# An SSM layer and two gated-MLP stages on one core: VectorE's work re-ordered in the last loop, tail and weight splitting with it

## The chip, the core and the metric

One core of a Trainium2 chip runs the whole program in one launch. The metric is the device time of that launch in microseconds, the median of several runs; lower is better. A measurement of this kernel tells some 0.2% from no change.

## What is computed

The input `x` is 16 sequences of 256 tokens with 128 channels. Four sub-layers each do `x = x + layernorm(f(layernorm(x)))`. The diff lies in the last two:

```python
# f = a selective state-space layer (L1_attn)
xn = _layernorm(x, ln_g, ln_b)
x_ssm, z = jnp.split(xn @ W_in, 2, axis=-1)
x_ssm = silu(causal_depthwise_conv(x_ssm, conv_w, conv_b))
dt = softplus(x_ssm @ dt_w + dt_b);  Bm = x_ssm @ B_w;  Cm = x_ssm @ C_w
# scan over time: h = h*exp(dt*A) + (dt*x)*B ; y = sum(h*C)
y = (_ssm_scan(x_ssm, dt, Bm, Cm, A) + x_ssm * D_param) * silu(z)
return x + y @ W_out

# f = a gated MLP with ternary weights (L1_ffn), hidden width 512
h = silu((x @ w1) * w1_s) * ((x @ w2) * w2_s)
h = gelu((h @ h1) * h1_s)
h = gelu((h @ h2) * h2_s)
return (h @ w3) * w3_s
```

The first two sub-layers (windowed attention; attention and experts) fill the first half of the time and are untouched.

## The kernel before, in words

Every engine runs its own hand-written list of instructions in order; semaphores join the lists. Nothing reorders them: an instruction that waits holds up all that stands behind it on its engine.

The last part is a loop `step_c(n)`, n = 0 to 15, written out on each engine. Step n carries the state-space layer of sequence n and, pipelined into it, parts of its neighbours: input of n+2, step size of n+1, output of n-1 and n-2. The state-space layer cuts time into chunks of 8; `decay_products(n)` (seven VectorE multiplies, L1313) and `terms(n, 0)`, `terms(n, 1)` are its inner sums.

Behind it run the MLP blocks b = 0 to 7, each of two sequences (512 tokens). Block b is *entering* in step 2b+4, *middle* in 2b+5, *ending* in 2b+6, *leaving* in 2b+7. So even steps from 4 have an entering and an ending block, odd steps from 5 a middle and a leaving one. Blocks 6 and 7 (`LAST` is 7) are handled in `last_step()` and `tail()`, after the loop.

The stages of a block, in order:
- `tokens_in(b)` (VectorE, statistics of the block's tokens, L108/L111), waits for GpSimd's `stored` of its second sequence; in step n that is `stored(n-3)`, which GpSimd runs in step n-1. Then `input_scale(b)` (GpSimd), `tokens_normed(b)` (VectorE), `tokens_turned(b)` (TensorE, L1632), `tokens_low(b)` (VectorE).
- for m = 0 to 3: `gate_and_up(b,m)` (TensorE, six products), `gated(b,m)` (ScalarE), `raised(b,m)` (VectorE, L1449), `high0(b,m)` (ScalarE), `low0(b,m)` (VectorE, L1457). A number is kept as a high and a low part, so that three fast products stand for one of full precision.
- `hidden(b,0,m)` (TensorE, twelve products), `hidden1(b,m)` (ScalarE: gelu into `raw[m % 2]`, L926, then the high part, L927), `low1(b,m)` (VectorE, the low part, L1461). `hidden1(b,2)` writes `raw0` again and so waits for `low1(b,0)`; `hidden1(b,3)` for `low1(b,1)`.
- `hidden(b,1,m)` (TensorE), which first wants all four `low1`; `hidden2(b,m)` (ScalarE, L932); `last_product(b)` (TensorE), `scaled(b)`, `tokens_out(b)`, `output_normed(b)` (VectorE) with `output_scale(b)` (GpSimd) between the last two, `added(b)` (GpSimd).

Of the state-space layer: `conv_input(t)` (VectorE, L1303) writes the scaled input that `turned_input(t)` (TensorE, L1632) turns; `statistics(t)` (VectorE) feeds GpSimd's `scales(t)` (L567 to L572); behind these GpSimd runs `skips`, `stored`, `products` (L559, L560; waits for ScalarE's `in_and_out`, L803). `states(t)` (VectorE, L1402 to L1404), `turned_states(t)` (TensorE, L1998), `states_out(t)` (ScalarE, L873), `from_states(t)` (TensorE, L1922), `gated(t)` (VectorE), `projected(t)` (TensorE, L1656), `residual(t)` (VectorE, L1413), `c_ln2.stats` (VectorE), `rstd_and_shift(t)` (GpSimd, L123 to L126), `output_norm(t)` (ScalarE, L132), `stored(t)` (GpSimd, L596).

The MLP's ten weight tiles are split in the loop's first steps: ScalarE makes the high half (`weight_heads`, L898), GpSimd the low one (`low_parts`, L542), both at the end of their steps. `low0(0,0)` in step 4 waits for all ten low halves (they go over memory that it writes), `high0(0,0)` for six.

## Time and profile before

| | |
|---|---|
| median of 3 runs | 998.78 us (997.71 to 999.11) |
| profiled execution | 998.78 us, of which the span 997.0 us |
| mean granted TensorE clock | 0.866 |
| TensorE / weight load | 849.1 / 692.8 us busy |
| VectorE | 677.9 us |
| ScalarE | 565.0 us |
| GpSimd | 446.3 us |

The loop `step_c` begins near 498 us, its odd-even pairs with both MLP parts near 595 us, `last_step` near 890 us and `tail` near 922 us. In a timeline row the first two numbers are start and length in us; "xN" merges N instructions; in square brackets stands how long the engine had been idle and whose work ended that. L numbers are lines of the kernel before.

### The profile page before, as it was taken

The page shows a single profiled execution, that of the slowest core. Times are in us where ns is not written, and L with a number is a line of the kernel's source. Part 1 is how long each engine was busy: PE and PEld are TensorE (multiplying, and loading weights), DVE is VectorE, ACT ScalarE, POOL GpSimd, SP SyncE. Part 2 cuts the span into 40 slices and gives each one's busy share as a digit, 9 for nine tenths or more (in the row PEclk, how much of TensorE's full clock was granted, in tenths as well). Part 3 has the DMA queues.
Part 4 walks back from the last instruction along what each step waited for, and adds up shares of the span by engine and source line. Part 5 has one row for each costly group of instructions (what it writes and reads, how often), then busy time and mean ns, then how long its engine had stood idle before and what let it go on. Part 6 is the DMA issues. An engine that isn't in the chain of part 4 may idle for free.

```text
span 997.0 us, 21501 instructions
## 1 busy us (share of the span) xinstructions
PE 849.1 (85%) x8256; PEld 692.8 (69%) x8256; DVE 677.9 (68%) x1989; ACT 565.0 (57%) x1066; POOL 446.3 (45%) x771
## 2 busy tenths in 40 slices
PE   4887845789999999988766779999999999879995
PEld 4777744668888888867544647877778686767774
DVE  3987863757878788753279957678696868764431
ACT  3553532346667676555566737675867758444541
POOL 1765762323545455345368833435363533340200
PEclk9877875559989898977877769999999999989998
DMA  8300002000000000000000000000000000000000
GB/s 281 99 24 12 24 22 62 26 1 2 2 2 3 1 3 2 2 2 1 0 1 1 1 0 1 1 1 12 1 12 1 12 1 1 11 11 1 12 1 21
DMA packets 22149, 16.76 MB, mean 17 GB/s; under 512 B 2576, under 2 KB 20376, under 8 KB 21792
## 3 DMA queue, kind: packets, MB, share of 16 engines
q1 hardware_dynamic: 21040, 14.77, 4.8%
q8 instruction: 65, 1.06, 0.5%
q10 hardware_dynamic: 1008, 0.63, 0.2%
q14 instruction: 36, 0.29, 0.1%
HBM read 11.20 MB, written 4.19 MB: 15 GB/s over the span
## 4 chain that ended last, share of the span: by engine, by line
PE 60%; DVE 19%; ACT 10%; issue 7%; POOL 3%; DMA 1%; ACTq 0%; POOLq 0%; SPq 0%; DVEq 0%
PE ps L1637 12%; PE ps L1639 8%; PE ps L1638 8%; PE ps L1716 7%; PE ps L1650 6%; PE ps L2063 3%; PE ps L1709 2%; DVE wall L1313 2%; PE ps L1632 2%; DVE vbd L1069 2%; PE ps L1656 2%; PE ps L1938 1%; PE ps L1992 1%; PE ps L1740 1%; DVE a_ln_st L108 1%
## 5 line engine op out<-in xcount | busy, mean ns | idle before, releaser
L1637 PE MATMUL ps<-h_h,wh_h 128*128 128x512 f32 x256 | 109.3, 427 | 16.8 <-ACT h_h L927 8.9
L1638 PE MATMUL ps<-h_h,wh_l 128*128 128x512 f32 x256 | 103.2, 403 | 0.0
L1639 PE MATMUL ps<-h_l,wh_h 128*128 128x512 f32 x256 | 102.9, 402 | 0.0
L1716 PE MATMUL ps<-w_e,he 128*128 128x128 f32 x512 | 88.0, 312 | 3.2 <-ACT he L723 2.9
L723 ACT ACTIVATE he<-ps,pp 128x256 f32<-128x256 f32 x128 | 59.7, 471 | 44.7 <-PE ps L1639 40.4
L1716 PEld LDWEIGHTS ps<-w_e,he 128*128 128x128 f32 x512 | 78.1, 224 | 5.4 <-ACT he L723 4.7
L582 POOL TENSOR_TENSOR term<-term 128x224 f32<-128x224 f32 (+2 forms) x48 | 36.8, 768 | 89.9 <-DVE term L1344 87.4
L1650 PEld LDWEIGHTS ps<-mov,hbd 32*128 32x128 f32 x2048 | 76.2, 227 | 0.0
L1650 PE MATMUL ps<-mov,hbd 32*128 32x32 f32 (+1 forms) x2048 | 75.2, 303 | 0.0
L1637 PEld LDWEIGHTS ps<-h_h,wh_h 128*128 128x128 f32 x256 | 49.9, 195 | 31.0 <-ACT h_h L927 9.9
L117 POOL TENSOR_TENSOR b_ln_ve<-b_ln_mv,eps 128x2 f32<-128x2 f32 x64 | 13.1, 204 | 112.2 <-DVE b_ln_mv L111 112.2
L1313 DVE TENSOR_TENSOR wall<-dec,wall 128x224 f32<-128x224 f32 (+6 forms) x112 | 50.3, 449 | 13.6 <-ACT dec L863 10.3
L1449 DVE SCALAR_TENSOR_TENSOR raw<-ps,pp,gate 128x512 f32<-128x512 f32 x32 | 23.8, 749 | 52.0 <-ACT gate L909 51.8
L1639 PEld LDWEIGHTS ps<-h_l,wh_h 128*128 128x128 f32 x256 | 50.0, 195 | 11.4
L1638 PEld LDWEIGHTS ps<-h_h,wh_l 128*128 128x128 f32 x256 | 50.1, 196 | 9.8
L697 ACT ACTIVATE tau<-ps 128x768 f32<-128x768 f32 x32 | 24.2, 809 | 56.3 <-PE ps L1650 56.3
L1637 PE MATMUL ps<-hTh,we_h 128*128 128x256 f32 x128 | 53.7, 420 | 0.0
L118 POOL TENSOR_TENSOR b_ln_rs<-b_ln_ve,half 128x2 f32<-128x2 f32 x64 | 45.9, 718 | 5.0
L926 ACT ACTIVATE raw<-ps,pp 128x512 f32<-128x512 f32 x32 | 21.9, 685 | 41.8 <-PE ps L1639 41.8
L1709 PE MATMUL ps<-hotTb,negsel 8*128 8x256 bf16 x128 | 37.8, 295 | 8.9 <-ACT he L723 6.9
L1638 PE MATMUL ps<-hTh,we_l 128*128 128x256 f32 x128 | 39.1, 306 | 0.0
L1637 PEld LDWEIGHTS ps<-hTh,we_h 128*128 128x128 f32 x128 | 25.9, 203 | 18.9 <-issue 7.6
(292 smaller groups left out, 2527.0 us busy)
## 6 DMA issues: line engine op xcount, KB each, us to landing
x<-in_x SPq DMA_DIRECT2D x16, 128.0 KB
w_h<-in_w_h SPq DMA_DIRECT2D x2, 1024.0 KB, 7.8
x<-x SPq DMA_DIRECT2D x16, 128.0 KB, 1.8
xB<-x SPq DMA_DIRECT2D x32, 64.0 KB
out_x<-xB SPq DMA_DIRECT2D x32, 64.0 KB
w_m<-in_w_m SPq DMA_DIRECT2D x3, 256.0 KB, 5.3
xB<-in_w_e SPq DMA_DIRECT2D x1, 512.0 KB
w_e<-in_w_e SPq DMA_DIRECT2D x1, 512.0 KB
```

Source lines behind the costliest of these rows:

```text
L118: pool.tensor_tensor(self.rs[l][:, :], self.ve[l][:, :], half[:, 0:self.k], ALU.pow).then_inc(self.rstd_ready, 1)
L582: chain.link(pool.tensor_tensor(y[:, :, j:CH], y[:, :, j:CH], wide[:, HALF - 1 - j, :, j:CH], ALU.add))
L697: act.activation(tau[l][:, 2 * k:2 * k + 2, :], ps[:, 4 * l + 2 * k:4 * l + 2 * k + 2, 0:NBLK * SPAN], ACT.Sigmoid, scale=ATT_SCALE).then_ ...
L723: act.activation(he[e % 2][:, :], ps[:, HE + e % 2, 0:NT], ACT.Gelu, bias=vec("b1", e)).then_inc(he_ready, 1)
L1313: ins = dve.tensor_tensor(wall[l][:, :, CH - 1 - j, j:CH], dec[l][:, 0, :, j:CH], wall[l][:, :, CH - j, j - 1:CH - 1], ALU.mult)
L1637: pe.matmul(dst, a_h, b_h, start=start, stop=True, skip_group_check=True)
L1638: pe.matmul(dst, a_l, b_h, start=False, stop=True, skip_group_check=True)
L1639: return pe.matmul(dst, a_h, b_l, start=False, stop=True, skip_group_check=True)
L1650: return pe.matmul(dst, hbd[l][heads(g), j, :, :].rearrange("p h s -> p (h s)"), mov[l][heads(g), BLK * j:BLK * j + w], start=False, stop= ...
L1709: pe.matmul(bk, negsel[:, e, :], hotTb[q % 2][:, :], start=True, stop=True, skip_group_check=True)
L1716: last = pe.matmul(ps[:, ACC, P * c:P * c + P], he[e % 2][:, P * c:P * c + P], w_e2[:, e, :], start=False, stop=True, skip_group_check=True)
L2063: last = pe.matmul(ps[:, last_bank(b), P * c:P * c + P], src[:, k, P * c:P * c + P], w_m3[:, k, :], start=(k == 0), stop=(k == HID - 1))
```

## The change

No computation is added or removed; five lists are re-ordered:
1. The ten weight tiles are split two per step in steps 0 to 4, instead of 2, 3, 3, 2 in steps 0 to 3.
2. VectorE's `tokens_in` goes to the front of even steps, ahead of `conv_input` and of the ending block's `low1(.,2)`, `low1(.,3)`.
3. In odd steps `low1(.,0)` and `low1(.,1)` go to the very end, and `output_normed` from behind `states` to ahead of `carried`.
4. In `last_step` TensorE runs `from_states(15)` ahead of `hidden(5,1,0)`, and VectorE its two `low1` behind `gated(15)`.
5. In `tail` GpSimd starts with `output_scale(5)`, and VectorE with `tokens_out(5)` and `output_normed(5)`.

```diff
-        def split_in_step(n):
-            edges = (0, 2, 5, 8, 10)
-            return edges[n:n + 2] if n < 4 else (0, 0)
...
 # GpSimd, step_c
-                for i in range(*split_in_step(n)):
-                    low_parts(i)
+                if n < 5:
+                    low_parts(2 * n)
+                    low_parts(2 * n + 1)
 # GpSimd, tail
                 chain.clear()
+                output_scale(LAST - 2)
                 c_ln2.rstd_and_shift(pool, chain, eps, half, minus, (NB - 1) % 4, NB)
                 stored(NB - 1)
                 input_scale(LAST)
-                output_scale(LAST - 2)
 # ScalarE, weight_heads and step_c
-                for hi, lo, w in last_weights[slice(*split_in_step(n))]:
+                for hi, lo, w in last_weights[2 * n:2 * n + 2]:
...
-                weight_heads(n)
+                if n < 5:
+                    weight_heads(n)
 # VectorE, step_c
+                if entering is not None:
+                    tokens_in(entering)
                 if have(2) and middle is None:
                     conv_input(n + 2)
...
                     low1(ending, 3)
-                if entering is not None:
-                    tokens_in(entering)
...
                     terms(n, 1)
-                if middle is not None:
-                    low1(middle, 0)
...
                     weighted_input(n + 1)
-                if middle is not None:
-                    low1(middle, 1)
+                if leaving is not None:
+                    output_normed(leaving)
...
                     states(n)
-                if leaving is not None:
-                    output_normed(leaving)
...
                     low0(entering, 0)
+                if middle is not None:
+                    low1(middle, 0)
+                    low1(middle, 1)
 # VectorE, last_step (b is 5, c is 6)
-                low1(b, 2)
-                low1(b, 3)
                 tokens_in(c)
                 from_states(NB - 1)
                 add_sums(NB - 1)
                 gated(NB - 1)
+                low1(b, 2)
+                low1(b, 3)
                 tokens_normed(c)
 # VectorE, tail (b is 6, c is 7)
+                tokens_out(b - 1)
+                output_normed(b - 1)
                 tokens_in(c)
-                tokens_out(b - 1)
                 low1(b, 0)
                 tokens_normed(c)
                 low1(b, 1)
-                output_normed(b - 1)
 # TensorE, last_step
+                from_states(NB - 1)
                 hidden(b, 1, 0)
-                from_states(NB - 1)
                 projected(NB - 1)
```

The first place is VectorE at the seam of step 9 and step 10. `L55 ISA` clears the chain's semaphore and begins step 10; `hc` is the end of `states`, `c_ln1` is `statistics(13)`, `c_xq` `conv_input(12)`, `d_ln1` `tokens_in(3)`, `h1_l` a `low1`, `d_y` `output_normed(1)`. Before:

```order
L1404 TENSOR_TENSOR hc0<-hd,ps 128x16x16
L140 TENSOR_SCALAR d_y<-d_y,d_ln2_mv0,d_ln2_rs0 128x128 x4
L108 BN_STATS c_ln1_st3<-xB 128x6 x2
L111 BN_AGGR c_ln1_mv3<-c_ln1_st3 128x2 x2
L108 BN_STATS c_ln2_st2<-c_r2 128x6 x2
L111 BN_AGGR c_ln2_mv2<-c_ln2_st2 128x2 x2
L55 ISA
L1303 TENSOR_SCALAR c_xq0<-xB,c_ln1_mv2,c_rs2 128x128 x2
L1461 TENSOR_TENSOR h1_l<-raw0,h1_h 128x512
L1461 TENSOR_TENSOR h1_l<-raw1,h1_h 128x512
L108 BN_STATS d_ln1_st0<-xB 128x6 x4
L111 BN_AGGR d_ln1_mv0<-d_ln1_st0 128x2 x4
```

And in the changed kernel, VectorE at the same seam:

```order
L1401 TENSOR_TENSOR hc0<-hd,ps 128x16x16
L108 BN_STATS c_ln1_st3<-xB 128x6 x2
L111 BN_AGGR c_ln1_mv3<-c_ln1_st3 128x2 x2
L108 BN_STATS c_ln2_st2<-c_r2 128x6 x2
L111 BN_AGGR c_ln2_mv2<-c_ln2_st2 128x2 x2
L1458 TENSOR_TENSOR h1_l<-raw0,h1_h 128x512
L1458 TENSOR_TENSOR h1_l<-raw1,h1_h 128x512
L55 ISA
L108 BN_STATS d_ln1_st0<-xB 128x6 x4
L111 BN_AGGR d_ln1_mv0<-d_ln1_st0 128x2 x4
L1300 TENSOR_SCALAR c_xq0<-xB,c_ln1_mv2,c_rs2 128x128 x2
```

`tokens_in` now stands ahead of `conv_input`, two `low1` have come to the end of step 9, and `output_normed` has left its place behind `states`.

The second place is GpSimd at the end of step 4: `xB` is `stored(2)`, `prod0` `products(6)`, `wh_l` the weights' low halves, `c_ln2` the next step's `rstd_and_shift(3)`. Before:

```order
L596 TENSOR_TENSOR xB<-xB,c_r2 128x256
L559 TENSOR_TENSOR prod0<-bcT0 128x256
L560 TENSOR_TENSOR prod0<-bcT0 128x128
L55 ISA
L123 TENSOR_TENSOR c_ln2_ve3<-c_ln2_mv3,eps 128x2
```

And in the changed kernel, GpSimd at the same place:

```order
L591 TENSOR_TENSOR xB<-xB,c_r2 128x256
L554 TENSOR_TENSOR prod0<-bcT0 128x256
L555 TENSOR_TENSOR prod0<-bcT0 128x128
L537 TENSOR_TENSOR wh_l<-w_h2,wh_h 128x512 x2
L55 ISA
L123 TENSOR_TENSOR c_ln2_ve3<-c_ln2_mv3,eps 128x2
```

The last two low halves now stand behind `products(6)`.

The third place is GpSimd in `tail`: `c_ln2_*3` is `rstd_and_shift(15)`, `xB<-xB,c_r3` `stored(15)`, `d_ln1` `input_scale(7)`, `d_ln2` `output_scale(5)`. Before:

```order
L123 TENSOR_TENSOR c_ln2_ve3<-c_ln2_mv3,eps 128x2
L124 TENSOR_TENSOR c_ln2_rs3<-c_ln2_ve3,half 128x2
L125 TENSOR_TENSOR c_ln2_nm3<-c_ln2_mv3,c_ln2_rs3 128x2
L126 TENSOR_TENSOR c_ln2_nm3<-c_ln2_nm3,minus 128x2
L596 TENSOR_TENSOR xB<-xB,c_r3 128x256
L117 TENSOR_TENSOR d_ln1_ve0<-d_ln1_mv0,eps 128x4
L118 TENSOR_TENSOR d_ln1_rs0<-d_ln1_ve0,half 128x4
L117 TENSOR_TENSOR d_ln2_ve0<-d_ln2_mv0,eps 128x4
L118 TENSOR_TENSOR d_ln2_rs0<-d_ln2_ve0,half 128x4
```

And in the changed kernel, GpSimd in `tail`:

```order
L117 TENSOR_TENSOR d_ln2_ve0<-d_ln2_mv0,eps 128x4
L118 TENSOR_TENSOR d_ln2_rs0<-d_ln2_ve0,half 128x4
L123 TENSOR_TENSOR c_ln2_ve3<-c_ln2_mv3,eps 128x2
L124 TENSOR_TENSOR c_ln2_rs3<-c_ln2_ve3,half 128x2
L125 TENSOR_TENSOR c_ln2_nm3<-c_ln2_mv3,c_ln2_rs3 128x2
L126 TENSOR_TENSOR c_ln2_nm3<-c_ln2_nm3,minus 128x2
L591 TENSOR_TENSOR xB<-xB,c_r3 128x256
```

The scale of block 5's output has gone ahead of sequence 15's normalisation and store.

## Rows read from the trace of the kernel before

**Rows 1.** The page's first part: busy us, share of the span, instructions, per engine.

```profile
PE 849.1 (85%) x8256; PEld 692.8 (69%) x8256; DVE 677.9 (68%) x1989; ACT 565.0 (57%) x1066; POOL 446.3 (45%) x771
```

**Rows 2.** Waits of TensorE, 500 to 1000 us: us in total, times, longest.

```profile
PE ps L1998 <- DVE hc L1404: 12.0, 5, 3.1
PE ps L1637 <- ACT h_h L927: 8.9, 5, 1.8
```

**Rows 3.** Timeline of VectorE: decay_products of steps 1, 3, 4 and 5.

```profile
516.94 5.26 DVE L1313 TENSOR_TENSOR wall<-dec,wall 128x224 f32<-128x224 f32 x7 [0.26 <-ACT dec L863]
...
549.67 5.79 DVE L1313 TENSOR_TENSOR wall<-dec,wall 128x224 f32<-128x224 f32 x7
...
567.80 4.19 DVE L1313 TENSOR_TENSOR wall<-dec,wall 128x224 f32<-128x224 f32 x7
...
603.54 2.29 DVE L1313 TENSOR_TENSOR wall<-dec,wall 128x224 f32<-128x224 f32 x7 [1.53 <-ACT dec L863]
```

**Rows 4.** Timeline of ScalarE and GpSimd: step 2's three weight halves.

```profile
549.33 1.66 ACT L898 ACTIVATE wh_h<-w_h 128x512 fp32r<-128x512 f32 x3
...
550.84 3.98 POOL L542 TENSOR_TENSOR wh_l<-w_h,wh_h 128x512 fp32r<-128x512 f32 x3
```

**Rows 5.** Timeline of VectorE: conv_input(6) and tokens_in(0) at the start of step 4.

```profile
565.41 1.23 DVE L1303 TENSOR_SCALAR c_xq<-xB,c_ln_mv,c_rs 128x128 f32<-128x128 f32 x2
566.60 0.87 DVE L108 BATCH_NORM_STATS2 d_ln_st<-xB 128x6 f32<-128x128 f32 x4
```

**Rows 6.** Timeline of all engines, from step 4 to step 5.

```profile
592.48 0.68 DVE L1457 TENSOR_TENSOR h_l<-raw,h_h 128x512 fp32r<-128x512 f32 x1
...
595.08 0.69 ACT L909 ACTIVATE gate<-ps,pp 128x512 f32<-128x512 f32 x1 [3.29 <-PE ps L1639]
...
596.52 1.17 POOL L559 TENSOR_TENSOR prod<-bcT 128x256 f32<-128x256 f32 x1 [8.17 <-ACT bcT L803]
...
596.86 0.65 PE L1637 MATMUL ps<-d_xh,wm_h 128*128 128x512 f32 x1
...
597.66 0.46 POOL L560 TENSOR_TENSOR prod<-bcT 128x128 f32<-128x128 f32 x1
```

**Rows 7.** Timeline of all engines, from step 9 to step 10.

```profile
725.59 0.61 PE L1656 MATMUL ps<-w_out,c_ya 128*128 128x128 f32 x4
...
729.75 0.48 DVE L108 BATCH_NORM_STATS2 c_ln_st<-xB 128x6 f32<-128x128 f32 x2
...
731.09 0.57 DVE L1303 TENSOR_SCALAR c_xq<-xB,c_ln_mv,c_rs 128x128 f32<-128x128 f32 x2
...
731.29 0.58 ACT L873 ACTIVATE hcT<-ps 128x512 f32<-128x512 f32 x1
731.58 1.28 DVE L1461 TENSOR_TENSOR h_l<-raw,h_h 128x512 fp32r<-128x512 f32 x2
...
732.92 0.50 PE L1637 MATMUL ps<-h_h,wh_h 128*128 128x512 f32 x1
...
734.62 0.87 DVE L108 BATCH_NORM_STATS2 d_ln_st<-xB 128x6 f32<-128x128 f32 x4 [1.76 <-POOL xB L596]
```

**Rows 8.** Stretches after a wait of TensorE: length, PE busy, granted clock, DMA, GB/s.

```profile
893.30:898.00 4.70, 4.64 (x15) 0.64 0.21 56
...
929.80:933.20 3.40, 3.40 (x17) 1.00 0.02 5
```

**Rows 9.** Timeline of TensorE in last_step: its first hidden product and projected(15).

```profile
893.36 0.50 PE L1637 MATMUL ps<-h_h,wh_h 128*128 128x512 f32 x1 [3.18 <-DVE h_l L1461]
...
900.47 0.74 PE L1656 MATMUL ps<-w_out,c_ya 128*128 128x128 f32 x4 [1.67 <-DVE c_ya L1359]
```

**Rows 10.** Timeline of all engines at the start of tail.

```profile
921.71 0.69 DVE L1468 TENSOR_TENSOR d_y<-ps,w_s 128x512 f32<-128x512 f32 x1 [0.23 <-PE ps L2063]
922.30 0.20 POOL L123 TENSOR_TENSOR c_ln_ve<-c_ln_mv,eps 128x2 f32<-128x2 f32 x1
...
929.79 0.63 PE L1632 MATMUL ps<-ident,d_xn 128*128 128x128 f32 x4 [2.48 <-DVE d_xn L140]
```

## The prediction, made before the changed kernel ran

> **What bounds the kernel now.** I read the page's busy times first: TensorE is busy 85% of the span, no other engine over 68% [rows 1]. So a change of order pays only where TensorE stands still, and costs wherever it makes TensorE stand. TensorE's own waits in the second half of the span say where that is [rows 2]: 12.0 us for VectorE's `hc` in five places (once in each of the steps 0 to 4), 8.9 us for ScalarE's `h_h` in five (once per odd step, 5 to 13). For VectorE it hardly waits in the steps from 5 to 14. Steps 0 to 4 are VectorE's, steps 5 to 15 TensorE's, and the tail a chain through all engines. Then I followed, in the timeline, the few rows around each place that the diff moves. The profiled execution took 998.78 us, of which 997.0 are the span; it is itself the median of the three, so the sum is added to 998.78.
>
> **1. Ten weight halves, 2,3,3,2 per step, become 2,2,2,2,2.** GpSimd's three `L542` of step 2 take 3.98 us [rows 4] and run beside VectorE's seven `L1313`, which then take 5.79 us; beside two of them they take 5.26 or 4.19, beside none 2.29 [rows 3]. VectorE sets the pace here, so two steps with one half fewer gain between 2 x 0.5 (5.79 against 5.26) and 2 x 1.6 (5.79 against 4.19). The `L542` that goes is 1.3 us of which VectorE loses about half or more; I take 2 x 1.0 = **2.0 us gained**. On the same rows the Trainium skill has a rule ("SBUF — State Buffer", "Who interferes with whom"): the port pair that VectorE and GpSimd share is an exclusive lock, and the loser blocks for the whole instruction. By it each half would cost VectorE its full 1.3 us, and the gain would be 2.6 instead of 2.0; the 5.79 us beside three halves is less than 2.29 + 3.98 = 6.27, so the trace bears it out only in part.
>
> The fifth pair now stands at the end of step 4, and this is new on the path. VectorE's last instruction of step 4, `low0(0,0)` at 592.48, waits for all ten halves (`m_low` 10); they have long been done today. Now: ScalarE makes the two high halves only after `gated(0,2)`, 595.08 + 0.69 = 595.8 [rows 6], and three of them take 1.66 [rows 4], so two bring 596.9. On GpSimd the two low halves stand behind `products(6)`, which waits for ScalarE's `in_and_out(6)` of step 5: today it starts at 596.52 and ends at 598.12 [rows 6], then 1.1 later, 599.3. Two halves at 1.3 each: 601.9. VectorE can't go on until then, and behind `low0(0,0)` (0.7) it has queued `raised(0,2)` (0.75), for which TensorE's `gate_and_up(0,3)` waits: 603.3 instead of 596.86 [rows 6], **6.4 us**. Nothing covers it: TensorE has 1.4 us of other work there and it is in front of the wait. After so long a gap TensorE's clock will be at the lower level, and the gate product and `from_states(4)` right behind are on the chain that the next waits follow: **1.6 us** more, the price of one fall of the clock (below), or 0.
>
> **2. `tokens_in` first in even steps.** It waits for `stored(n-3)` on GpSimd. Step 4: `conv_input` ran 565.41 to 566.64 while that store ended, and `tokens_in` followed at 566.60 [rows 5]. Swapped, 1.2 us of VectorE's work leaves the wait and goes behind it, on VectorE's path: **1.2 us**.
>
> In steps 6, 8, 10, 12 it is worse, and the odd step before matters too. Take 9 to 10 [rows 7]. In step 9 `low1(2,0)` and `low1(2,1)` leave the middle and `output_normed` goes from behind `states` to ahead of `carried`. VectorE gets ahead, but `residual` needs TensorE's `L1656`, 725.59 + 0.61 = 726.2, so it gains only 0.5 there; with the 1.1 us of `output_normed` gone from behind `states`, `statistics(13)` (729.75) comes 1.5 earlier, at 728.25. From its start to the start of `tokens_in` (734.62) GpSimd's chain (scales, skip, store) takes 4.87 us: 733.1. `tokens_in` itself takes 1.2, so `conv_input`, at 731.09 today, starts at 734.3 and ends at 734.9. TensorE, in order, comes to `turned_input(12)` at about 731.4 and stands there till 734.95. Behind it: `from_states(9)`, and `hidden(2,1,0)`, which wants `low1(2,3)`: VectorE's two `low1` now end at 734.9 + 1.28 = 736.15. `hidden` starts at 736.15 instead of 732.92 [rows 7]: **3.2 us**. In step 5 no block is leaving, so `statistics(9)` gains only 0.5; from the same chain 3.6. Together 3.6 + 3 x 3.2 = **13.2 us**.
>
> The delay of ScalarE that comes with it is inside this: `hidden1(2,2)` reuses `raw0` and so waits for `low1(2,0)`, which now ends at about 730.4, some 5.5 us after that activation starts today; two times 1.3 us and then the state copy `L873` put that at 733.0 instead of 731.29. TensorE needs it at 735.3, so it costs nothing as long as TensorE waits for `conv_input`; without that wait it would cost 1.5.
>
> Clock. TensorE stood 3.18 us before 893.36, and the next 4.7 us ran at a granted clock of 0.64 on average [rows 8]: twelve products in 4.6 us instead of 3.0. After 2.48 us before 929.79 it stayed at 1.00 [rows 8]. The new gap is 3.5 us, nearer to the first: **4 x 1.6 = 6.4 us** (0 to 6.4; the even step has no later wait to swallow it).
>
> Step 14 has no `conv_input`, and its store came early; only ScalarE's delay is left: `hidden1(4,3)` is 0.8 later, and so is `from_states(13)`: **0.8 us**.
>
> **3. The last step.** Today TensorE stands 3.18 us before `hidden(5,1,0)` and 1.67 before `projected(15)` [rows 9], both with the lower clock behind. With `from_states(15)` first and the last `low1` behind `gated(15)`, the state copy comes at 893.5 (low1(5,0) ends 890.3, two ScalarE pairs at 1.3, the copy 0.6), `from_states` ends 894.5, VectorE needs 1.5 for its three operations and 1.3 for two `low1`: `hidden(5,1,0)` at 897.4 instead of 893.36, 4.0 later and slow as today. But then `projected` no longer waits and `hidden(5,1,1)` runs at full clock: 905.4 for today's 905.5. **-0.1 us** (-1.7 to +1.6 by the clock).
>
> **4. The tail.** GpSimd starts with `output_scale(5)`. Its statistics come from `tokens_out(5)` behind `scaled(5)`, 921.71 + 0.69 [rows 10], + 1.25 = 923.7; it takes 1.3, so `rstd_and_shift(15)`, which starts at 922.30 today [rows 10], starts at 925.0. In series behind it: ScalarE's `output_norm(15)`, `stored(15)`, `tokens_in(7)`, `input_scale(7)`, `tokens_normed(7)`: TensorE turns the tokens at 932.1 instead of 929.79 [rows 10]: **2.35 us**. Its gap grows from 2.48 to 4.8 us, so that by the rows above the clock falls: **1.6 us**. Everything behind is TensorE's.
>
> Sum: -2.0 + 6.4 + 1.6 + 1.2 + 13.2 + 6.4 + 0.8 - 0.1 + 2.35 + 1.6 = 31.7 us; 998.8 + 31.7 = **1030.5 us**, slower by 3.2%.
>
> **Rivals.**
> (a) The clock holds in the new gaps. For it: 1.00 after 2.48 us. Against: 3.18 us. 31.7 less 6.4, 1.6 and 1.6 is 22.1: 1020.9 us. Chance 0.16.
> (b) TensorE doesn't stand at `turned_input`, because the store is done by then. It would have to land at 729.9, and with it `statistics` at 725, before `L1656` is out; against it is exactly that row. Then ScalarE's 1.5 us per pair decides: 31.7 - 13.2 - 6.4 + 6 = 18.1, 1017 us. Chance 0.06.
> (c) The ten halves are in time (if GpSimd could take the last two before `products(6)`); against it is their order. 31.7 - 8.0 = 23.7, 1022.5 us. Chance 0.06.
> (d) Not slower: VectorE is the bound in the pairs after all, and what it no longer idles before `low1` (1.1 us) and some 0.4 us that TensorE waits for it come off each of six odd steps, 9 us, while `tokens_in` only fills the idle 1.76 us that stood before it [rows 7]. With the clock whole: -9 - 2.0 + 6.4 + 1.2 - 0.1 + 2.35 = -1.2, 997.6 us. It decides once the wait for the store is not longer than VectorE's other work, some 1.3 us of `low1`. Against: TensorE hardly waits for VectorE in the pairs. Chance 0.04.
> (e) The clock also falls at the 1.8 us waits of the odd steps of [rows 2] (8.9 in five), 1.6 us each: 3 to 5 more falls are 1035 to 1038.5. Chance 0.08.
>
> **How the numbers follow.** The sum as it stands has 0.60. The range goes from (b) with the larger gain of part 1, 1016, to the sum with two or three more falls of the clock and the smaller gain, 1039. A measurement tells 0.2%, 2 us, from no change here. Faster 0.02 and same 0.02 are (d); slower 0.96 is all the rest.
>
> **What would show it.** In the new profile: TensorE's waits have `L1632 <- c_xq` four times at about 3.5 us; VectorE's `low0(0,0)` has a wait of some 9 us for GpSimd's weight half; ScalarE's `h_h`/`raw` of odd steps come in two pairs close together some 5.5 us later; the gap before the tail's token turn is near 4.8 us; the granted clock of `hidden(.,1,0)` in steps 6 to 12 is near 0.64. I am wrong if pairs of steps still take 55 us, or if TensorE's waits there are for something else.

## The result, and the profile after the change

| | before | after |
|---|---|---|
| median | 998.25 us (989.50 to 999.11) | 1038.95 us (1035.55 to 1040.91) |
| profiled execution / span | 998.78 / 997.0 us | 1045.45 / 1043.7 us |
| mean granted TensorE clock | 0.866 | 0.846 |
| TensorE busy | 849.1 us | 868.4 us |

The ratio is 1.0424, 95% interval 1.0361 to 1.049: slower by 4.2%, 42 us on 998.8. Forecast were 1030.5 us (3.2%) with a range up to 1039; 1.0424 x 998.78 is 1041. The sign was right, the size 10.6 us too small, and the range ended 2 us too low. (Its terms, added again, give 31.45 us; the text has 31.7.)

Two things of the measurement belong beside this. The 0.2% named ahead is too fine: in these rounds the kernel before ran from 989.42 us, at a granted clock of 0.877, to 1001.49 us, at 0.858 (one slow execution of 1007.88 us left out), and the intervals below are 0.25% to 0.65% wide each way. And the profiled execution of after is the longest of its five, 6.5 us above the median of the other four. The stretches read from it add up to 46.7 us, not 42.

The page's first part, after [answers to rows 1]:

```profile
PE 868.4 (83%) x8256; PEld 709.5 (68%) x8256; DVE 681.3 (65%) x1989; ACT 565.0 (54%) x1066; POOL 449.4 (43%) x771
```

The same 8256 matmuls keep TensorE busy 19.3 us longer, and it stands idle 27.4 us longer (1043.7 - 868.4 against 997.0 - 849.1). The granted clock is lower in the same measure: busy time times mean clock is 735.3 before and 734.7 after, and between 734.0 and 741.5 in all fourteen kernels here with these 8256 matmuls. So about 19 of the 46.7 us between the two profiles are clock and 27 are standing still. The prediction had 9.6 us of clock and 21.9 of the rest: most of the miss is clock.

TensorE's waits of after, from 480 us on [answers to rows 2] (engine, line, waited for: us in total, times, longest):

```profile
PE ps L1628 <- DVE c_xq L1300: 25.5, 6, 5.7
PE ps L1633 <- DVE raw L1446: 13.4, 9, 6.5
PE ps L1994 <- DVE hc L1401: 11.9, 6, 3.0
PE ps L1633 <- ACT h_h L923: 8.9, 5, 1.8
PE ps L1628 <- DVE d_xn L140: 6.0, 1, 6.0
PE ps L1918 <- ACT hcT L869: 5.6, 2, 4.3
```

Line numbers of after are 4 or 5 lower than before, VectorE's 3 lower. In the first row TensorE waits at `turned_input` for `conv_input` (`c_xq`). Its 5.7 stands in the profile of before too, at 505.58, and is the only such wait there. New are 3.53 us in step 4 and 4.05 to 4.08 us in each of the steps 6, 8, 10 and 12. The 6.5 in the second row is `gate_and_up(0,3)`, the 6.0 the token turn of the tail, the 4.3 `from_states(15)`. Apart from the 3.53 in step 4 these are the places that the prediction named.

Where the profiled time came in, by the start of the same TensorE instruction in both traces, with the prediction's terms for the same stretch:

| up to | before | after | added | predicted |
|---|---|---|---|---|
| `pairs(0,0)` (code not touched) | 498.00 | 500.21 | 2.2 | 0 |
| `gate_and_up(0,3)`, step 5 | 596.86 | 602.94 | 3.9 | 5.6 |
| the same of step 7 | 651.48 | 667.24 | 9.7 | 6.8 |
| step 9 | 707.35 | 729.22 | 6.1 | 4.8 |
| step 11 | 761.93 | 790.22 | 6.4 | 4.8 |
| step 13 | 816.55 | 851.47 | 6.6 | 4.8 |
| step 15 | 869.10 | 907.69 | 3.7 | 0.8 |
| `gate_and_up(6,3)`, last step | 916.45 | 958.06 | 3.0 | -0.1 |
| token turn of the tail | 929.79 | 974.87 | 3.5 | 2.35 |
| end | 997.0 | 1043.7 | 1.6 | 1.6 |

Single profiles differ by some us also where the code is the same, as the first line shows, so lines of 1 us prove nothing alone. But in seven of the eight stretches behind step 5 more was added than predicted, by 1.1 to 3.1 us; up to step 5 it was less. The places are the foreseen ones. What was too cheap, or left out of the sum, is mostly the clock in and around them.

The stretch up to step 5 has three parts. Steps 2 and 3 are shorter: from `turned_states` of step 1 to that of step 3 before takes 33.25 us (531.03 to 564.28) and after 31.37; 2.0 less was said. Step 4 takes 20.58 instead of 18.09 us; 1.2 more was said. And from there to the gate product, `gate_and_up(0,3)`, it is 17.74 instead of 14.49; 6.4 more was said. The last difference is small because before ran that part at a granted clock of 0.50 in its profile, and after at 0.80. The kernel best below, which has no such wait, needs 11.49 us at 0.86, 6.2 less than after. So the wait costs about what was said, and half of it is hidden by the low clock in the profile of before.

**From step 4 to 5** [rows 6]. Timeline of after, all engines:

```profile
595.86 1.14 ACT L894 ACTIVATE wh_h<-w_h 128x512 fp32r<-128x512 f32 x2
...
597.76 0.68 POOL L554 TENSOR_TENSOR prod<-bcT 128x256 f32<-128x256 f32 x1 [6.66 <-ACT bcT L799]
598.82 2.49 POOL L537 TENSOR_TENSOR wh_l<-w_h,wh_h 128x512 fp32r<-128x512 f32 x2
...
601.34 0.69 DVE L1454 TENSOR_TENSOR h_l<-raw,h_h 128x512 fp32r<-128x512 f32 x1 [7.32 <-POOL wh_l L537]
602.94 0.79 PE L1633 MATMUL ps<-d_xh,wm_h 128*128 128x512 f32 x1 [6.50 <-DVE raw L1446]
```

The chain is the one foreseen: ScalarE's halves, GpSimd's halves behind `products(6)`, `low0(0,0)` after 7.32 us (said: some 9), `gate_and_up(0,3)` at 602.94 (said: 603.3, on the trace of before, which is 2.2 us earlier when the loop begins).

**From step 9 to 10** [rows 7]. Timeline of after; the gates at 729.22 and 707.35 put it 21.87 behind before:

```profile
750.11 0.48 DVE L108 BATCH_NORM_STATS2 c_ln_st<-xB 128x6 f32<-128x128 f32 x2
751.43 1.26 DVE L1458 TENSOR_TENSOR h_l<-raw,h_h 128x512 fp32r<-128x512 f32 x2
...
751.43 0.71 POOL L564 TENSOR_TENSOR c_ve<-c_ve,eps 128x2 f32<-128x2 f32 x1
752.22 1.35 POOL L565 TENSOR_TENSOR c_rs<-c_ve,half 128x4 f32<-128x4 f32 x1
754.76 0.72 POOL L591 TENSOR_TENSOR xB<-xB,c_r 128x256 f32<-128x256 f32 x1
...
755.51 0.88 DVE L108 BATCH_NORM_STATS2 d_ln_st<-xB 128x6 f32<-128x128 f32 x4 [2.82 <-POOL xB L591]
756.72 0.57 DVE L1300 TENSOR_SCALAR c_xq<-xB,c_ln_mv,c_rs 128x128 f32<-128x128 f32 x2
757.44 0.66 PE L1628 MATMUL ps<-ident,c_xq 128*128 128x128 f32 x2 [4.08 <-DVE c_xq L1300]
```

`statistics(13)` starts at 750.11 - 21.87 = 728.24; 728.25 was said. From there to `tokens_in` are 5.40 us; 4.87 was said. The difference is in GpSimd's two rows: `L564` 0.71 instead of 0.19, `L565` 1.35 instead of 1.02, while VectorE runs the moved `low1` (`L1458`, 1.26 us from 751.43). In a_undo_low1 (below), where no `low1` stands there, the two rows are short again, the chain takes 4.56 us (746.85 to 751.41), and TensorE waits 3.23 us at `turned_input` of step 10. Timeline of GpSimd in a_undo_low1:

```profile
748.17 0.20 POOL L564 TENSOR_TENSOR c_ve<-c_ve,eps 128x2 f32<-128x2 f32 x1
748.45 1.02 POOL L565 TENSOR_TENSOR c_rs<-c_ve,half 128x4 f32<-128x4 f32 x1
```

In after VectorE waits 2.82 us for the store, and TensorE 4.08 for `conv_input`.

Stretches of after behind a wait, against [rows 8] (length, PE busy, PE load, VectorE, ScalarE, GpSimd busy, granted clock, DMA, GB/s):

```profile
602.94:606.95 4.01, 4.01 (x15) 3.43 (x16) 0.55 (x1) 1.05 (x2) 0.59 (x1) 0.59 0.00 0
743.78:746.80 3.02, 3.02 (x13) 2.53 (x14) 3.02 (x7) 2.20 (x5) 2.63 (x6) 1.00 0.02 5
757.44:764.23 6.79, 6.79 (x23) 5.85 (x24) 6.22 (x14) 6.27 (x14) 5.97 (x9) 0.57 0.10 27
866.00:870.60 4.60, 4.60 (x14) 3.71 (x15) 4.10 (x8) 2.19 (x5) 4.13 (x8) 0.66 0.00 0
938.11:943.60 5.49, 5.49 (x13) 4.33 (x14) 0.98 (x4) 0.00 (x0) 0.00 (x0) 0.50 0.02 3
```

The third row is `turned_input`, `from_states` and `hidden(2,1,0)` of step 10: 6.79 us at a mean of 0.57, that is mostly at 1.2 GHz. Work that would take 0.57 x 6.79 = 3.9 us at 2.4 GHz takes 6.8: the fall costs 2.9 us, not 1.6. The second and fourth row are `hidden(.,0,2)` behind the same 1.78 us wait for `h_h`: once at full clock in 3.0 us, once in 4.5. It is slow in three of five odd steps of after (618.99, 681.77, 866.00) and was in one of five before.

### The profile page after: what moved, and what is told of

Same layout as the page of the kernel before. It is cut to its first block, busy times and chain, and to the rows that moved or that the text cites. A ratio compares the mean times of both kernels' runs of the same rounds, so it can differ in the third digit from the quotient of the medians.

```text
span 1043.7 us, 21501 instructions
## 1 busy us (share of the span) xinstructions
PE 868.4 (83%) x8256; PEld 709.5 (68%) x8256; DVE 681.3 (65%) x1989; ACT 565.0 (54%) x1066; POOL 449.4 (43%) x771
## 4 chain that ended last, share of the span: by engine, by line
PE 62%; DVE 17%; ACT 9%; POOL 6%; issue 5%; DMA 1%; ACTq 0%; POOLq 0%; SPq 0%; DVEq 0%
PE ps L1633 12%; PE ps L1634 8%; PE ps L1635 8%; PE ps L1712 6%; PE ps L1646 6%; PE ps L2059 3%; PE ps L1705 2%; PE ps L1628 2%; PE ps L1652 2%; PE ps L1934 2%; PE ps L1918 2%; DVE vbd L1066 2%; DVE wall L1310 1%; PE ps L1736 1%; ACT L852 1%
## 5 line engine op out<-in xcount | busy, mean ns | idle before, releaser
L1633 PE MATMUL ps<-h_h,wh_h 128*128 128x512 f32 x256 | 114.9, 449 | 16.4 <-ACT h_h L923 8.9
L1634 PE MATMUL ps<-h_h,wh_l 128*128 128x512 f32 x256 | 107.8, 421 | 0.0
L1635 PE MATMUL ps<-h_l,wh_h 128*128 128x512 f32 x256 | 107.3, 419 | 0.0
L1633 PEld LDWEIGHTS ps<-h_h,wh_h 128*128 128x128 f32 x256 | 53.3, 208 | 31.6 <-ACT h_h L923 9.9
L117 POOL TENSOR_TENSOR b_ln_ve<-b_ln_mv,eps 128x2 f32<-128x2 f32 x64 | 13.2, 206 | 112.1 <-DVE b_ln_mv L111 112.1
L1635 PEld LDWEIGHTS ps<-h_l,wh_h 128*128 128x128 f32 x256 | 52.8, 206 | 12.6
L1634 PEld LDWEIGHTS ps<-h_h,wh_l 128*128 128x128 f32 x256 | 53.3, 208 | 10.7
L1310 DVE TENSOR_TENSOR wall<-dec,wall 128x224 f32<-128x224 f32 (+6 forms) x112 | 48.2, 431 | 14.8 <-ACT dec L859 11.4
L928 ACT ACTIVATE hid<-ps,pp 128x512 f32<-128x512 f32 x20 | 13.7, 687 | 54.8 <-PE ps L1635 54.7
L1338 DVE TENSOR_TENSOR term<-wall,ps 128x512 f32<-128x512 f32 (+1 forms) x28 | 21.3, 760 | 30.9 <-PE ps L1988 30.7
```

Source lines behind the costliest of these rows:

```text
L1310: ins = dve.tensor_tensor(wall[l][:, :, CH - 1 - j, j:CH], dec[l][:, 0, :, j:CH], wall[l][:, :, CH - j, j - 1:CH - 1], ALU.mult)
L1633: pe.matmul(dst, a_h, b_h, start=start, stop=True, skip_group_check=True)
L1634: pe.matmul(dst, a_l, b_h, start=False, stop=True, skip_group_check=True)
L1635: return pe.matmul(dst, a_h, b_l, start=False, stop=True, skip_group_check=True)
```

## Experiments

Ratios are against runs of the kernel before on the same chip, and 0.001 of a ratio is 1 us. Medians of different experiments come from different chips, so experiments are compared by their ratios. A pair is the time from `gate_and_up(.,3)` of one odd step to that of the next. "b_" kernels are before with one thing changed, "a_" and "c_after" kernels are after with one thing changed.

**Which parts cost.**

b_tokens_in, part 2 of the change alone:

```diff
 # VectorE, step_c
+                if entering is not None:
+                    tokens_in(entering)
                 if have(2) and middle is None:
                     conv_input(n + 2)
...
                     low1(ending, 3)
-                if entering is not None:
-                    tokens_in(entering)
```

> The kernel before with part 2 alone (tokens_in first in even steps). Theory S (the wait for the store): conv_input of steps 6, 8, 10 and 12 stands behind a wait for GpSimd's store; the store is not earlier here than today (734.6 in the pair 9 to 10), so hidden(.,1,0) starts some 5 us later, and the clock falls in the gap, 1.6 to 2.6 us more: 4 x 7, and 1.2 in step 4 and 0.4 in step 14: +29 us, 1028. Rival W (the work itself): only the 1.25 us of tokens_in come ahead of TensorE's next input, six times: +7 us, 1006.

Measured 1029.08 us, ratio 1.0293 (1.0262 to 1.0325). This one move by itself costs as much as two thirds of the whole change. The 29 us are what theory S said.

b_low1, `low1(.,0)` and `low1(.,1)` at the end of the odd steps alone:

```diff
-                if middle is not None:
-                    low1(middle, 0)
...
-                if middle is not None:
-                    low1(middle, 1)
...
                 if entering is not None:
                     low0(entering, 0)
+                if middle is not None:
+                    low1(middle, 0)
+                    low1(middle, 1)
```

> The kernel before with the two low1 of odd steps at the end, and nothing else. Theory S: ScalarE's second pair of hidden1 starts some 5 us later, the state copy 1.5 us later, and TensorE waits that long in from_states of the next step; six times, +9 us (1007), up to +17 if the clock falls in these short gaps. TensorE's wait for c_xq stays near zero. Rival W: this is the part that holds TensorE up, through raw0, and it costs most of the 40: +25 or more.

Measured 1029.56 us, 1.0283 (1.0233 to 1.0333): 28 us, where theory S allowed 17 and rival W began at 25. By size the rival was right. ScalarE's row in b_low1's timeline shows the delay:

```profile
672.45 0.67 ACT L926 ACTIVATE raw<-ps,pp 128x512 f32<-128x512 f32 x1
673.15 0.63 ACT L927 ACTIVATE h_h<-raw 128x512 fp32r<-128x512 f32 x1
683.43 0.69 ACT L926 ACTIVATE raw<-ps,pp 128x512 f32<-128x512 f32 x1 [8.60 <-DVE h_l L1461]
...
685.92 0.58 ACT L873 ACTIVATE hcT<-ps 128x512 f32<-128x512 f32 x1
```

`hidden1(.,2)` stands 8.60 us for `low1(.,0)`, the state copy comes late, and TensorE waits 1.02 us for `conv_input` and then 1.55 for the copy. The same kernel by stretches: `hidden(.,0,2)`, and then `from_states` with `hidden(.,1,0)`:

```profile
672.60:677.05 4.45, 4.45 (x13) 3.60 (x14) 2.47 (x4) 2.19 (x5) 3.07 (x6) 0.66 0.00 0
686.55:693.33 6.78, 6.78 (x21) 5.72 (x22) 5.92 (x18) 6.74 (x15) 5.22 (x9) 0.54 0.02 6
```

The pair from step 7 takes 61.3 us (gates at 658.06 and 719.35) instead of 54.6, what before needs for the pair from step 9 (707.35 to 761.93). Of these 6.7 us 2.6 are waits; for the other 4.1 the low clock is enough: 6.78 x 0.46 = 3.1 and 4.45 x 0.34 = 1.5. `hidden(.,0,2)` is slow in all five odd steps of this kernel. The path is the one of theory S, with a wait for `conv_input` that it had denied and a clock that it had priced too low.

a_undo_tokens_in, after with part 2 put back:

```diff
-                if entering is not None:
-                    tokens_in(entering)
                 if have(2) and middle is None:
                     conv_input(n + 2)
...
                     low1(ending, 3)
+                if entering is not None:
+                    tokens_in(entering)
```

> The changed kernel with tokens_in back behind conv_input and low1 (part 2 undone). Theory S: the waits for c_xq go, from_states waits 1.5 us for ScalarE's state copy instead: 6.3 less 1.5 per pair, four pairs, and 1.2 in step 4: 20 us less, 1019. Rival W: 1.25 us per even step: 7 us less, 1032.

Measured 1026.14 us, 1.0274 (1.0233 to 1.0315): 15 us less than after, between the two (20 and 7).

a_undo_low1, after with the two `low1` put back:

```diff
+                if middle is not None:
+                    low1(middle, 0)
...
+                if middle is not None:
+                    low1(middle, 1)
...
-                if middle is not None:
-                    low1(middle, 0)
-                    low1(middle, 1)
```

> After, with low1(middle,0) and low1(middle,1) put back into the middle of the odd steps (output_normed stays where the change put it). Theory overlap (the delay of ScalarE that the moved low1 causes lies inside the wait for conv_input, so moving them costs next to nothing once tokens_in stands first; the 28 us of b_low1 alone are no term of the sum): TensorE's wait at turned_input becomes about 5 us instead of 4.07, the wait for hcT goes, ratio 1.036 to 1.044, within 5 us of after. Rival (the two parts add up, each with its own wait): 20 us or more less than after, ratio about 1.02.

Measured 1037.71 us, 1.0439 (1.0396 to 1.0481): nothing comes back. Alone, part 2 and the two `low1` cost 29 and 28 us; together not 57, since taking one of them out of after gives 15 and 0. The prediction's claim that ScalarE's delay lies inside the wait for `conv_input` holds. The size of the wait missed: in steps 6 to 12 it is 3.23, 5.37, 3.23 and 3.26 us, where about 5 was expected each time. So two things changed and made up for each other: the waits got shorter, and `hidden(.,0,2)` is slow in four of five odd steps, in after in three.

a_early_store, after with GpSimd's store moved ahead of the scales and the skip:

```diff
 # GpSimd, step_c
+                if have(-2):
+                    stored(n - 2)
                 if have(4):
                     scales(n + 4)
                 if have(0):
                     skips(n)
-                if have(-2):
-                    stored(n - 2)
```

> The changed kernel, with one thing more: GpSimd runs stored(n-2) ahead of scales(n+4) and skips(n), so that the store is done some 6 us earlier; VectorE's order is that of the changed kernel. Theory S: VectorE no longer waits before tokens_in; TensorE's wait before turned_input falls from 4.07 to about 1.2 us and the clock holds in these gaps: 3.2 to 5.8 us less per pair, 4 pairs: 1016 to 1026 against 1039. Rival W: VectorE has the same work in the same order, so no more than 2 us change.

Measured 1022.84 us, 1.024 (1.0202 to 1.0278). The wait at `turned_input` falls from 4.07 to 1.33 us (626.34, 684.24, 743.33, 800.96), and 18 us of the 42 go by the ratios. So what `tokens_in` waits for is GpSimd's chain up to the store. The 1.33 us that stay are VectorE's own work: in step 10 the two `low1` (740.08), `tokens_in` (741.27) and `conv_input` (742.47) follow each other without a gap. The clock was expected to hold behind this shorter wait and does not: in step 10 `hidden(2,1,0)` begins with products of 0.77 and 0.63 us, at full clock 0.50 and 0.40.

b_split, the weight halves alone:

```diff
-            edges = (0, 2, 5, 8, 10)
-            return edges[n:n + 2] if n < 4 else (0, 0)
+            edges = (0, 2, 4, 6, 8, 10)
+            return edges[n:n + 2] if n < 5 else (0, 0)
```

> Before with part 1 of the change alone (weight halves 2,2,2,2,2 over steps 0 to 4). By the prediction: 2.0 us gained in steps 2 and 3, low0(0,0) waits some 9 us for GpSimd's last half, gate_and_up(0,3) 6.4 us late, and 0 to 1.6 us for one fall of the clock: +4.4 to +6, ratio 1.0045 to 1.006. A rival, that the later waits of the steps 5 to 15 absorb the delay: 0 to +1. Another, that this one gap alone starts a long stretch of low clock in the pairs of steps: +10 or more.

Measured 1004.22 us, 1.0084 (1.0059 to 1.0109): 8.4 us, where 6 were predicted with the clock. The wait of `gate_and_up(0,3)` is 6.49 us, and from `turned_states` of step 1 to that of step 3 it is 31.34 us, 1.9 less than before: the gain of part 1 is there.

b_last_step, the last step alone:

```diff
 # VectorE, last_step
-                low1(b, 2)
-                low1(b, 3)
                 tokens_in(c)
                 from_states(NB - 1)
                 add_sums(NB - 1)
                 gated(NB - 1)
+                low1(b, 2)
+                low1(b, 3)
 # TensorE, last_step
-                hidden(b, 1, 0)
                 from_states(NB - 1)
+                hidden(b, 1, 0)
```

> Before with the change of the last step alone (VectorE's two low1 behind gated(15), TensorE's from_states(15) ahead of hidden(5,1,0)). The prediction: hidden(5,1,0) 4.0 us later, hidden(5,1,1) at full clock, -0.1 in all (-1.7 to +1.6). Rival, from the trace of after, where TensorE stood 4.33 us for hcT, then 2.79 for the low halves and was slow in both: hcT is late there because ScalarE is late, which is part of this step alone: +2 to +4.

Measured 996.26 us, 1.0018 (0.9988 to 1.0049), not told from no change, and so in accord with the -0.1. Its `from_states(15)` waits 1.09 us and `hidden(5,1,0)` 2.92. But this is not the case that was predicted: `low1(5,0)` and `low1(5,1)` are not late here, and `hidden(5,1,0)` comes 1.9 us later than before instead of 4.0. In after, where they are late, the stretch adds 3.0 us.

b_tail, the tail alone:

```diff
 # GpSimd, tail
+                output_scale(LAST - 2)
                 c_ln2.rstd_and_shift(pool, chain, eps, half, minus, (NB - 1) % 4, NB)
                 stored(NB - 1)
                 input_scale(LAST)
-                output_scale(LAST - 2)
 # VectorE, tail
+                tokens_out(b - 1)
+                output_normed(b - 1)
                 tokens_in(c)
-                tokens_out(b - 1)
                 low1(b, 0)
                 tokens_normed(c)
                 low1(b, 1)
-                output_normed(b - 1)
```

> Before with the changes of the tail alone. The prediction: the token turn 2.35 us later, its gap 4.8 us, and 1.6 us for the clock: +2.4 to +4, ratio 1.0024 to 1.004. Rival, that VectorE's low1(6,.) behind tokens_out and output_normed are late too and TensorE waits for them: +6 or more.

Measured 1001.75 us, 1.006 (1.0031 to 1.009): 6 us for 4. VectorE's and GpSimd's rows just ahead of the token turn, which waits 5.97 us (said: 4.8):

```profile
929.59 2.05 DVE L140 TENSOR_SCALAR d_xn<-xB,d_ln_mv,d_ln_rs 128x128 f32<-128x128 f32 x4
...
929.53 1.26 POOL L607 TENSOR_TENSOR xB<-xB,d_y 128x512 f32<-128x512 f32 x1
931.79 1.09 PE L1632 MATMUL ps<-ident,d_xn 128*128 128x128 f32 x4 [5.97 <-DVE d_xn L140]
```

`tokens_normed(7)` takes 2.05 us. Before it took 1.11, with GpSimd's `added(5)` (`L607`) later. That is the second suspect beside the clock: two engines that meet.

The parts together: 8.4 + 1.8 + 6.0 = 16.2 us, each known to some 3 us, so that `tokens_in` and the moves in the odd steps hold some 26 of the 42 us. 21.6 were predicted for them.

**The clock.** c_after_fill_in gives TensorE something to do in the wait, with nothing that it waits for coming sooner:

```diff
 # TensorE
+            def pad(dst, k):
+                for i in range(k):
+                    pe.matmul(dst, wm_h[:, 0, 0:P], wh_h[:, 0, 0, 0:dst.shape[-1]], start=True, stop=True, skip_group_check=True)
 # TensorE, turned_input(t)
                     pe.wait_ge(S["c_zs_"], t)
+                if t >= 8 and t % 2 == 0:
+                    pad(ps[:, IN, :], 14)
                 turn(IN, c_xq[t % 2], 2, S["c_xn_"], t + 1, S["c_t_ps"])
```

> After with the 14 spare products ahead of turned_input(8), (10), (12), (14) alone, none in the odd steps. It splits the 12 us between after and c_after_fill. Theory clock, even steps: turn, from_states and hidden(.,1,0) lose 3.0 us at the low clock in each of four places, so 10 to 12 us less than after: 1027 to 1029. Rival (most of the 12 us came from the odd steps' fills): 1035 or more.

Measured 1033.22 us, 1.0368 (1.0326 to 1.041). The stretch of this kernel that answers to 757.44 to 764.23 of after:

```profile
755.16:762.00 6.84, 6.84 (x35) 5.92 (x36) 6.27 (x14) 6.78 (x15) 6.03 (x9) 1.00 0.11 28
```

In 6.84 us run 35 matmul records where after had 23, at a granted clock of 1.00; the spare products lie ahead of it, from 750.78 to 754.34. Up to `turned_input` nothing has moved: from the gate product of step 9 it takes 28.2 us in both kernels. From there to the gate product of step 11 it takes 30.2 us instead of 32.8. The pairs, in us:

| pair of steps | before | after | c_after_fill_in | c_after_fill |
|---|---|---|---|---|
| 5 to 7 | 54.62 | 64.30 | 61.57 | 59.98 |
| 7 to 9 | 55.87 | 61.98 | 58.44 | 58.42 |
| 9 to 11 | 54.58 | 61.00 | 58.39 | 58.45 |
| 11 to 13 | 54.62 | 61.25 | 58.43 | 58.40 |
| 13 to 15 | 52.55 | 56.22 | 55.05 | 53.37 |
| odd steps with a slow `hidden(.,0,2)` | 7 | 5, 7, 13 | 5, 13 | none |

In the pairs from step 5, 9 and 11 the odd steps are alike in after and c_after_fill_in, and the fall of the clock in the even step costs 2.7, 2.6 and 2.8 us. In the pair from step 7 the slow `hidden(.,0,2)` went as well, and both together cost 3.5. So the four falls in even steps cost some 2.7 us each, 10.8 in all, where the prediction had 6.4 and the expectation here 10 to 12.

The totals say this less well. By the ratios c_after_fill_in is 5.6 us faster than after, with intervals that overlap, and 1.0368 x 998.8 is 1035.6, where the rival began at 1035. In its profile the part from the gate product of step 5 to the end is 13.3 us shorter than in after (427.4 against 440.8), but that product comes 4.0 us later (606.98 against 602.94), behind code that is the same. The clock's share in the even steps rests on the traces, and how much of it the average execution pays stays open.

c_after_fill has these products and six more in each odd step, with part of `hidden(.,0,1)` moved into the wait for `h_h`:

```diff
 # TensorE, odd steps
-                    hidden(middle, 0, 1)
+                    first_part(middle, 1)
...
+                    second_part(middle, 1)
                     hidden(middle, 0, 2)
```

`first_part` makes six spare products, which the next ones overwrite, and the first six of `hidden(middle,0,1)`; `second_part` makes the other six.

> After, with 14 spare products (3.5 us) into the IN bank ahead of turned_input(8), (10), (12), (14), inside the 4.07 us in which TensorE stands for VectorE's conv_input, and the same six spare products in the odd steps. Nothing that it waits for comes sooner. Theory clock: turned_input, from_states and hidden(.,1,0) run at full clock, 4 x 2.6 = 10 us less, and 2 to 6 more from the odd steps: 1022 to 1029. Rival (the waits alone make the 40 us): no change, 1036 to 1041.

Measured 1025.72 us, 1.031 (1.0247 to 1.0373), 11 us less than after by the ratios. No odd step is slow any more, and that gives another 1.6 us in the pair from step 5 and 1.7 in the pair from step 13.

c_low1_fill, b_low1 with that odd-step part alone:

> b_low1 (before, with low1(middle,0) and low1(middle,1) at the end of the odd steps) whose TensorE also does six spare products of 512 columns in each odd step (1.5 us, overwritten before anything reads them), with six real ones of hidden(middle,0,1) moved into the 1.78 us wait ahead of hidden(middle,0,2). Theory clock (the 31 us of b_low1 are partly the fall of the clock that follows this wait in every odd step: hidden(.,0,2) in 4.4 us instead of 3.0, and what stands behind it): 5 x 1.4 = 7 us less than b_low1 and up to 15 us less if the low clock also goes from the turn, from_states and hidden(.,1,0) of the even step. Rival (late inputs alone set the time, the clock costs nothing net): no change against b_low1, within 2 us.

Measured 1020.34 us, 1.0246 (1.02 to 1.0292). `hidden(.,0,2)` takes 3.0 us in all five odd steps and the pairs from step 7, 9 and 11 take 58.6 or 60.2 us instead of 61.3 or 61.4; but `from_states` behind the waits of 1.02 and 1.55 us stays slow. By the ratios it is 3.7 us faster than b_low1, with intervals that overlap, where 7 to 15 were expected; the two profiles differ by 11.9. Theory clock was right for the place it filled and too hopeful for the one behind.

c_before_fill, before with the same:

> Before, with the same six spare products and the same move in odd steps. Control: the wait of 1.78 us is followed by a low clock in one of five places there, so theory clock expects 0 to 2 us less; the rival expects the same time; if the spare products cost time of their own it is up to 5 x 1.5 = 7.5 us more.

Measured 998.39 us, 1.0025 (0.9996 to 1.0054). Where the clock hardly fell there is nothing to win by this.

**Two engines that meet.** b_tokens_in_quiet and b_tail_quiet move only GpSimd's `added` out of the way; a_quiet has both:

```diff
 # GpSimd, step_c, odd steps (b_tokens_in_quiet)
                 if leaving is not None:
+                    if n + 3 < NB:
+                        pool.wait_ge(S["c_xn_"], n + 4)
                     added(leaving)
 # GpSimd, tail (b_tail_quiet)
+                    else:
+                        pool.wait_ge(S["d_xn_"], LAST + 1)
                     added(b)
```

> b_tokens_in, but GpSimd's added(leaving) of the odd steps waits until conv_input of the next step is done. In b_tokens_in conv_input takes 1.54 us beside added in steps 8, 10, 12 (before: 0.57), and TensorE waits 5.2 to 5.4 us at turned_input. Theory contention: conv_input 0.57 again, the wait 4.3 us, 3 x 1 us off and less for the clock, 1 to 5 us less than b_tokens_in. Rival: no change in either.

VectorE, GpSimd and TensorE in step 8 of b_tokens_in:

```profile
689.30 1.54 DVE L1303 TENSOR_SCALAR c_xq<-xB,c_ln_mv,c_rs 128x128 f32<-128x128 f32 x2
...
689.25 1.25 POOL L607 TENSOR_TENSOR xB<-xB,d_y 128x512 f32<-128x512 f32 x1
690.99 0.66 PE L1632 MATMUL ps<-ident,c_xq 128*128 128x128 f32 x2 [5.28 <-DVE c_xq L1303]
```

and VectorE and TensorE in step 8 of b_tokens_in_quiet:

```profile
689.20 0.57 DVE L1305 TENSOR_SCALAR c_xq<-xB,c_ln_mv,c_rs 128x128 f32<-128x128 f32 x2
689.91 0.66 PE L1634 MATMUL ps<-ident,c_xq 128*128 128x128 f32 x2 [4.32 <-DVE c_xq L1305]
```

The operation is 0.57 us again and the wait 0.96 shorter. The total, 1028.07 us, 1.0324 (1.0286 to 1.0362), can't be told from b_tokens_in's, as 3 us in 1000 can't here.

> b_tail, but GpSimd's added(5) waits until tokens_normed(7) is done. In b_tail tokens_normed(7) takes 2.05 us beside added(5) (before: 1.11) and the token turn starts 16.8 us after gate_and_up(6,3) instead of 13.3. Theory contention (VectorE is slow there because GpSimd works beside it): 1.1 us again, the token turn 15.8 us after gate_and_up(6,3), total 1 us less than b_tail, ratio 1.005. Rival (it is slow for another reason): 2.05 us as before, no change.

Timeline of VectorE and TensorE:

```profile
936.32 1.12 DVE L140 TENSOR_SCALAR d_xn<-xB,d_ln_mv,d_ln_rs 128x128 f32<-128x128 f32 x4
...
937.58 1.09 PE L1634 MATMUL ps<-ident,d_xn 128*128 128x128 f32 x4 [5.00 <-DVE d_xn L140]
```

1.12 us again, and the token turn waits 5.00 instead of 5.97; it starts 15.9 us after `gate_and_up(6,3)` (921.72). Total 1001.78 us, 1.0042 (0.9987 to 1.0096), the half per cent too wide to show 1 us.

> After with both of these waits of GpSimd. In after conv_input takes 0.57 us already and its wait of 4.07 us is long because VectorE's low1 and GpSimd's scales slow each other down, which stays. Theory contention: only the tail gains, 1 us or a little more. Rival, that added is what makes the 4.07: 3 us less.

Measured 1044.58 us, 1.0497 (1.0452 to 1.0542), not faster than after and by its ratio rather slower. The wait at `turned_input` stays at 4.06 to 4.08, as theory contention said, and the tail's is 5.01. Why the total did not follow by 1 us stays open. Its profiled execution is 1.8 us shorter than that of after; its longest, 1051.58 us, had a granted clock of 0.839, lower than any of after.

**A version that beats both.** The same three places, without a wait made:

```diff
-            edges = (0, 2, 5, 8, 10)
+            edges = (0, 2, 4, 6, 8, 10)
...
 # ScalarE, step_c: the fifth pair of halves of step 4
+                if n == 4:
+                    weight_heads(n)
                 if entering is not None:
                     turned_tokens(entering)
 # GpSimd, step_c
+                if n == 4:
+                    low_parts(8)
+                    low_parts(9)
                 if have(2):
                     products(n + 2)
...
-                if have(-2):
+                if have(-2) and n < NB:
                     stored(n - 2)
 # GpSimd, tail
                 c_ln2.rstd_and_shift(pool, chain, eps, half, minus, (NB - 1) % 4, NB)
+                stored(NB - 2)
                 stored(NB - 1)
 # TensorE, last_step
-                hidden(b, 1, 0)
                 from_states(NB - 1)
+                hidden(b, 1, 0)
```

> Before with three edits of the same places done so that no wait is made. (1) Halves 2,2,2,2,2, but the fifth pair of ScalarE ahead of turned_tokens(0) in step 4 (idle 576 to 579) and GpSimd's ahead of products(6) (idle 588.3 to 596.5): -2.0 by rows 3. (2) TensorE's from_states(15) ahead of hidden(5,1,0), VectorE's order as before: the 3.19 us wait holds 1.1 us of work, projected no longer waits: -1 to -3. (3) GpSimd's rstd_and_shift(15) ahead of stored(14) (which waits for ScalarE), so that output_norm(15) and stored(15) come 1.3 to 1.7 us earlier and the wait of 2.48 us ahead of the token turn shrinks to about 1: -1.5 to -3. In all 989 to 994 where before is 998.8, ratio 0.990 to 0.995. Rival (the places do not bound the end): no change.

Measured 986.17 us, 0.9914 (0.9885 to 0.9944): 8.6 us faster. GpSimd's halves of step 4, the state product of the last step and the token turn of the tail in its timeline:

```profile
588.46 2.51 POOL L542 TENSOR_TENSOR wh_l<-w_h,wh_h 128x512 fp32r<-128x512 f32 x2
...
889.15 1.10 PE L1930 MATMUL ps<-cbd,hcT 128*128 128x64 f32 x8 [1.07 <-ACT hcT L878]
891.27 0.50 PE L1645 MATMUL ps<-h_h,wh_h 128*128 128x512 f32 x1 [1.02 <-DVE h_l L1469]
...
919.81 0.63 PE L1640 MATMUL ps<-ident,d_xn 128*128 128x128 f32 x4 [0.58 <-DVE d_xn L140]
```

The halves are done at 591, ahead of `low0(0,0)`. The wait of 3.18 us of [rows 9] is now two of 1.07 and 1.02 around a useful product, the 2.48 of [rows 10] is 0.58, and the wait of 1.67 for `projected` is gone. No run has one of the three edits alone. In the profiles the stretch from `turned_states` of step 1 to that of step 3 is 1.9 us shorter than before (31.37 against 33.25), the one from the gate product of step 15 to that of the last step 5.7 (41.66 against 47.35, at a granted clock of 0.96 against 0.89), and the one from there to the token turn 1.9 (11.40 against 13.34).

## Why the prediction came out as it did

**What bounds the kernel: right.** TensorE bounds steps 5 to 15, and where the change makes it stand in them the time grows.

**Part 1, -2.0 + 6.4 + 1.6 = 6.0: mechanism right, 8.4 (5.9 to 10.9) measured.** The order of events and the 6.49 us wait are as said. The gate product and `from_states(4)` behind it ran at a granted clock of 0.59, as said. The excess is within the measurement. The gain in steps 2 and 3 is 1.9 us in the profiles of b_split, after and best alike, so 2.0 was right, and the 2.6 by the Trainium skill's rule ("SBUF — State Buffer", "Who interferes with whom") is too much here.

**Part 2, with the moves in the odd steps, 1.2 + 13.2 + 6.4 + 0.8 = 21.6: mechanism right, size off, some 26 measured.** `statistics` comes when it was said, the wait for the store is there, TensorE stands four times at `turned_input`, and ScalarE's delay hides inside it. Three terms were too small:
- "Clock ... 4 x 1.6 = 6.4". This is the step that failed. The 1.6 was read off one product, `hidden(5,1,0)` of [rows 8]. In the even steps the turn of the input and `from_states` stand between the wait and that product and are slow too: 0.57 over 6.79 us. By filling the wait it comes to some 2.7 us each, 10.8 in all, 4.4 more than said. The rows for it were in hand: [rows 8] gives the clock behind a wait, and what TensorE does there in step 10 can be counted. Beside the even steps there are falls that the sum did not have at all, in the odd steps (below). Together they make the clock's part of the two profiles 19 us instead of 9.6.
- "GpSimd's chain takes 4.87 us". It takes 5.40, since the same change puts `low1` beside it: 4.07 us of standing instead of 3.5, 0.5 us four times. Without the `low1` beside it, in a_undo_low1, it takes 4.56.
- The 1.2 us of step 4: 2.5 in after's profile, with a wait of 3.53 us for `conv_input` that was not foreseen.

Of rival (e), a fall at the 1.8 us waits of odd steps, a part came true: three of five in after and one of five before. Filling those of steps 5 and 13 gave 1.6 and 1.7 us.

**Step 14, 0.8: right without the clock.** The profile of after has 3.7 there. The wait for `hcT` in step 14 is 1.29 us (before 0.46), as said. The other 2.9 are low clock: `hidden(4,0,2)` of step 13 and `hidden(4,1,0)` behind that wait took 1.4 and 1.5 us more (866.00 to 870.45 against 831.08 to 834.11; 879.24 to 883.81 against 842.05 to 845.08). Where both ran at full clock, in a_quiet and c_after_fill, the stretch is 53.4 us, 0.8 to 0.9 more than before.

**Last step, -0.1: 3.0 in after's profile; b_last_step (+1.8, -1.2 to 4.9) does not test it.** In after `hidden(5,1,0)` starts 2.1 us later than said, since `low1(5,0)` is late: `output_normed(4)` ahead of it takes 2.31 us for 1.53, beside GpSimd's sums. And it runs at 0.50 where 0.64 was taken.

**Tail, 2.35 + 1.6 = 4.0: mechanism right, 6.0 (3.1 to 9.0) measured.** The wait is 5.97, not 4.8. The 1.6 us of clock is what the profiles show behind the token turn. Of the excess 0.94 is `tokens_normed(7)` beside `added(5)`: with `output_scale(5)` first `added(5)` is ready earlier too, and starts just then. The prediction followed the moved instruction and not the one that it releases.

On this meeting of VectorE and GpSimd the Trainium skill has a rule that I had used for part 1 alone: in "SBUF — State Buffer", "Who interferes with whom", a `tensor_scalar` may run in a mode with two ports, whoever comes first then holds the shared pair for the whole instruction, and the other blocks. b_tokens_in bears it out: the 0.57 us of `c_xq` become 1.54 beside an `added` of 1.25 us that started 0.05 earlier, and are 0.57 again without it.

**Range and chances.** The sign was given 0.96 and came. The range's upper end was made of the sum with two or three more falls at 1.6 us each. With 2.7 us for each of the four falls it would have reached 1043 and held the result. Behind step 5 the terms were nearly all off in the same direction: a change that makes late things later lengthens the waits, lowers the clock behind them and brings engines together, so such errors do not cancel. That the profile of before ran slowly ahead of step 5, and so hid half of the 6.4 us there, is chance and no merit of the sum.

## What to carry to other kernels

Price a new wait of TensorE as the wait and the work behind it: take the granted clock in a stretch behind a wait of like length, count what runs in the new place until the clock is back, and don't carry over the loss of a single instruction. When an instruction moves, look at what its new neighbours on the other engines do in the same microseconds, and also at what it releases early. An instruction that waits at the front of a queue holds all behind it: here one call on VectorE, 1.2 us of work in each of six steps, cost 29 us, though VectorE idled anyway.

## What the runs showed of the hardware that I had not expected

- After the same 1.78 us wait with the same work on both sides TensorE's clock falls in some executions of the step and not in others: one of five before, three of five after, five of five in b_low1. What differs is what came ahead; no run here separates it further.
- `conv_input` took 0.57 or 1.54 us and `tokens_normed` 1.11 or 2.05, by whether one 1.25 us addition of GpSimd stood beside it. Both times they came back when that addition was moved.
- A step at full clock need not end earlier. In a_undo_low1 only step 7 has `hidden(.,0,2)` at full clock, and it is followed by a wait of 5.37 us and the longest pair, 63.1 us. There `added` starts beside `conv_input` (689.36 and 689.34), which takes 1.61 us. In the two pairs behind it the product is slow, `added` starts 3.1 us after `conv_input`, the wait is 3.2 us and the pair takes 61.9 and 61.6. In b_tokens_in `added` stands beside `conv_input` in step 12 although the product of step 11 is slow, so the one does not follow from the other.
- Two `low1` of VectorE, 1.26 us of work, beside GpSimd's chain of small operations made the chain 5.40 us long instead of 4.56.
- Parts of a re-ordering don't add up: 29 and 28 us alone are 26 together.
